# Attention: the P V matmuls of four units issued together

### What does this kernel compute?

```
xl    = ln(x); q, k, v = xl @ wq + bq, xl @ wk + bk, xl @ wv + bv      # rotary factors on q and k
probs = softmax(q k^T / sqrt(64))                                      # per head, 1024 x 1024
att   = probs @ v
x     = x + att @ wo
x     = x + gelu-like MLP(ln(x))                                       # hidden width 512
# after two layers: x = ln(x + attention part), then x = ln(x + 16 experts, top 4, and a shared one)
```

### Which lines change?

The call of `attend` behind every unit is replaced by a loop that runs behind every fourth unit and issues the four calls r = 0 to 3 of the quarter in a row. The four calls of the last quarter of the last block, which come after the attention loop, are as before.

```
+BURST = 4
...
                     transpose_probs(n, u, 1)
-                    if u >= 4:
-                        attend(n, par, u // 4 - 1, u % 4)
-                    elif has_c:
-                        attend(n - 1, 1 - par, QUARTERS - 1, u)
+                    for r in range(u % 4 - BURST + 1, u % 4 + 1) if u % BURST == BURST - 1 else ():
+                        if u >= 4:
+                            attend(n, par, u // 4 - 1, r)
+                        elif has_c:
+                            attend(n - 1, 1 - par, QUARTERS - 1, r)
                     for item in items[len(early):]:
                         stage_c(n - 1, *item)
```

### Where does the old version spend its time?

The page is one execution under the profiler, slowest core; times in us unless marked ns, Lnnn a source line. Parts: engine busy times, 40 slices in busy tenths (PEclk is TensorE's granted clock), DMA queues, the critical chain, the costliest instruction groups (busy, mean ns, idle before and its releaser), DMA issues.

```text
span 837.6 us, 13305 instructions
## 1 busy us (share of the span) xinstructions
PE 798.4 (95%) x4712; PEld 570.7 (68%) x4712; DVE 566.8 (68%) x1354; ACT 517.4 (62%) x938; POOL 187.3 (22%) x204
## 2 busy tenths in 40 slices
PE   5599999999999999999999999999998999999996
PEld 2366667777777777777677777667766676666664
DVE  4455776576477557648756764876597878898874
ACT  2377686677757757776876767687355544444442
POOL 1000100010010001001001100012144457766665
PEclk9699999999999999999999999999999999999998
DMA  4806005004201500420140044000000000000000
GB/s 128 254 4 148 1 20 134 1 1 100 65 1 27 127 1 4 102 51 26 34 118 2 1 103 125 1 14 1 13 1 1 1 25 26 26 0 26 14 14 25
DMA packets 19714, 36.97 MB, mean 44 GB/s; under 512 B 3040, under 2 KB 3616, under 8 KB 19520
## 3 DMA queue, kind: packets, MB, share of 16 engines
q1 hardware_dynamic: 19648, 36.12, 16.6%
HBM read 8.85 MB, written 2.10 MB: 13 GB/s over the span
## 4 chain that ended last, share of the span: by engine, by line
PE 81%; DVE 11%; issue 3%; ACT 3%; DMA 1%; POOL 1%; SPq 0%; POOLq 0%; DVEq 0%; ACTq 0%
PE ob L321 15%; PE tb L310 15%; PE sc L299 13%; PE sc L441 8%; PE mcb L375 7%; PE mcb L369 5%; PE mcb L357 4%; PE mab L341 3%; DVE pt L899 2%; PE mab L345 1%; PE tb L466 1%; PE ob L479 1%; PE ob L482 1%; PE ob L480 1%; DVE score L838 1%
## 5 line engine op out<-in xcount | busy, mean ns | idle before, releaser
L700 DVE TENSOR_REDUCE nmax<-sc 128x1 f32<-128x1024 f32 x128 | 156.6, 1224 | 135.5 <-PE sc L299 135.0
L538 ACT COPY pt<-tb 128x512 f32<-128x512 f32 x256 | 151.1, 590 | 142.7 <-PE tb L310 142.0
L310 PE MATMUL tb<-ident,prob 128*128 128x128 f32 x1024 | 161.0, 280 | 5.1 <-ACT pt L538 4.2
L299 PE MATMUL sc<-kst,qst 128*128 128x512 f32 x512 | 152.4, 420 | 9.4 <-DMA qst<-parts 9.4
L310 PEld LDWEIGHTS tb<-ident,prob 128*128 128x128 f32 x1024 | 115.8, 141 | 60.5 <-issue 37.8
L545 ACT ACTIVATE prob<-sc,nmax 128x1024 f32<-128x1024 f32 x128 | 145.0, 1132 | 8.5 <-DVE nmax L700 8.5
L321 PE MATMUL ob<-pt,v 128*64 128x256 f32 x1024 | 138.1, 391 | 1.2 <-ACT att L551 0.4
L1139 POOL TENSOR_SCALAR ve<-mv 128x4 f32<-128x4 f32 x48 | 15.1, 314 | 524.1 <-DVE mv L710 340.9
L299 PEld LDWEIGHTS sc<-kst,qst 128*128 128x128 f32 x512 | 88.4, 193 | 21.1 <-DMA qst<-parts 9.6
L321 PEld LDWEIGHTS ob<-pt,v 128*64 128x64 f32 x1024 | 62.9, 136 | 41.0 <-issue 22.5
L441 PE MATMUL sc<-kst,qst 128*128 128x512 f32 x256 | 86.8, 420 | 0.0
(11 more groups left out here) (139 smaller groups left out, 1109.7 us busy)
## 6 DMA issues: line engine op xcount, KB each, us to landing
qst<-parts SPq DMA_DIRECT2D x64, 256.0 KB, 4.2
kst<-parts SPq DMA_DIRECT2D x64, 128.0 KB, 2.3
xn<-x_in SPq DMA_DIRECT2D x8, 256.0 KB, 2.9
out<-pt SPq DMA_DIRECT2D x8, 256.0 KB, 2.0
x<-x_in SPq DMA_DIRECT2D x3, 512.0 KB, 6.2
cw<-c_w SPq DMA_DIRECT2D x2, 515.0 KB, 5.2
tab<-tables SPq DMA_DIRECT2D x1, 1024.0 KB, 6.8
tab<-moe_w SPq DMA_DIRECT2D x2, 512.0 KB, 5.5
```

Of the source, the lines that this page charges most:

```text
L299: last = nc.tensor.matmul(sc[h][:, kh * HALF:(kh + 1) * HALF], qst[par][h][:, low, qt * P:(qt + 1) * P], kst[par][h][:, kh * HALF:(kh + 1) ...
L310: last = nc.tensor.transpose(tb[:, i * P:(i + 1) * P], prob[h][:, kt * P:(kt + 1) * P], ident[:])
L538: nc.scalar.copy(pt[q % 2][:, h, 4 * fill:4 * fill + 4, (qt % 2) * P:(qt % 2 + 1) * P], tb[:].rearrange("p (k c) -> p k c", c=P)).then_inc ...
L700: nc.vector.tensor_reduce(nmax[:, u % 4:u % 4 + 1], sc[h][:], AX.X, ALU.max, negate=True).then_inc(max_done, 1)
```

### How fast was the old version?

| | before |
|---|---|
| time, median of 3 runs | 841.14 us |
| span of the profiled execution | 837.6 us |
| TensorE matmul busy | 798.4 us, 95% |
| TensorE weight load busy | 570.7 us, 68% |
| VectorE busy | 566.8 us, 68% |
| ScalarE busy | 517.4 us, 62% |
| chain that ended last | PE 81%, DVE 11%, issue 3%, ACT 3% |
| its lines | ob L321 15%, tb L310 15%, sc L299 13%, sc L441 8% |

### What was expected?

The prediction took TensorE, busy 95% of the span, as the bound where the change acts. From 841 us it added 63 us of waits for the copy and took off 15 us for the bursts: 889 us, range 866 to 904.

### Faster or slower?

New time over old: 1.0629, so slower.

The kernel after takes 892.88 us (median of 4 runs, 890.75 to 893.64) against 839.81 us before (4 runs): a ratio of 1.0629, 95% interval 1.0602 to 1.0656. The profiled execution's span went from 837.6 to 891.8 us.

What follows compares the result with a forecast made beforehand.

Steps and rivals of the forecast that it cites:

- The mechanism: Between a unit's second transposes and the next unit's first: P V matmuls hide ScalarE's copy out of tb, 0.8 to 1.0 us.
- nine units of a block lose 0.8 to 1.0 us each: Units with nothing else behind the second transposes: TensorE waits for the copy, say 0.88 us each, 63 us over 8 blocks.
- nothing is lost where another item stands behind the second transposes: Units 4, 5 and 10 of a block: another item stands in the gap, so no loss was counted.
- the bursts give back 15 us: P V matmuls, 32 in a row: 3.60 us against 4.08 us in four groups, about 15 us back over 31 bursts.
- The sum: Whole kernel: 841 + 63 - 15 = 889 us.
- The way to a time that is not slower: At tb, ScalarE runs ahead, its copy ending before TensorE asks: 826 us; faster by over 0.5% 0.03, within 0.5% 0.03.

### Why was the prediction right?

The forecast was 889 us, and 892.88 us were measured. The main cause of the slowdown is TensorE waiting for ScalarE to copy the transposed probabilities out of the one PSUM bank that all transposes share: these waits rose from 4.2 us (6 times) to 65.2 us (85 times), in a span that grew by 54.2 us. Before the change, a unit's P V matmuls ran on TensorE just while the copy ran. Once they were gathered behind every fourth unit, the gap was empty in most of the others, and the gathered matmuls still had to be done.

- The mechanism held. In a unit without an MLP item the transposes used to start 0.14 us after the copy had ended, and start 0.15 us after it now that they wait for it, so the P V matmuls had covered the copy almost exactly. The P V matmuls moved alone to another place in the unit, without gathering them, left the same gap empty and gave 926.17 us (one run) against 839.87 us before. With a second bank for three units of seven blocks, the gathered kernel came down from 892.88 to 876.12 us, and 17.3 us of these waits went.
- That nine units of a block lose 0.8 to 1.0 us each, counted as 0.88 and 63 us in all, held. Unit 8, with a projection and an MLP item, took 4.52 us with its P V matmuls, from its first transposes to those of the next unit, and takes 4.33 us without them: 1.02 us of work taken out gave back 0.19 us, so 0.83 us were lost. Over all 72 such units the trace gives 61.7 us, 0.86 us each. The idle part of such a loss is mostly 0.77 us. The work taken out was counted as 1.03 and 1.02 us; the two places it was read from give 1.06 and 1.01 us from start to start, and the mean of the 124 groups before the change is 1.02 us.
- That nothing is lost where another item stands behind the second transposes (units 4, 5 and 10) failed for two of the three. In the timeline after, these are units 4 and 5 of a block:

```profile
350.09 0.79 ACT L579 ACTIVATE xl<-mcb,cw 128x512 f32<-128x512 f32 x1
...
350.76 0.38 ACT L553 COPY att<-ob 128x256 f32<-128x256 f32 x1
351.01 1.14 ACT L547 ACTIVATE prob<-sc,nmax 128x1024 f32<-128x1024 f32 x1
...
351.24 1.13 PE L358 MATMUL mcb<-wo,att 64*128 64x128 f32 x8
...
352.11 0.61 ACT L540 COPY pt<-tb 128x512 f32<-128x512 f32 x1
...
352.87 0.63 PE L311 MATMUL tb<-ident,prob 128*128 128x128 f32 x4 [0.50 <-ACT pt L540]
...
355.87 0.66 PE L311 MATMUL tb<-ident,prob 128*128 128x128 f32 x4
...
357.16 0.96 PE L370 MATMUL mcb<-xl2r,w1r 128*128 128x512 f32 x3 [0.63 <-DVE x L754]
```

  In unit 4 the output projection is too short a cover: ScalarE there also has a normalization of the MLP's input (0.79 us) and the copy of the attention (0.38 us) ahead of the exponential, so the transposes' copy comes later and TensorE waits 0.50 us. In unit 5 the item left in the gap itself waits for VectorE, which the P V matmuls had hidden as well (0.63 us). Over seven blocks these are 7 x 1.13 = 7.9 us of idle time that the sum did not have, and 8.3 us from unit to unit. In unit 10 nothing was lost; 1.0 us more came back there, over seven blocks, than the P V matmuls had taken.
- That the bursts give back 15 us held: 3.60 us against 4.08 in four groups, 31 times. TensorE's busy time fell by 11.7 us only. In the gaps left empty nothing overlaps the last 0.07 us of a group of transposes any more (P V used to start 0.53 us into a group of 0.60 us); 72 times this is some 5 us, an estimate.
- The sum by the trace: 65.9 us more idle time, less 11.7 us of busy time, is 54.2 us. From unit to unit it is 61.7 us in the nine units and 8.3 us in units 4 and 5, less 1.0 us in unit 10 and 14.9 us in the bursts: 54.1 us, where the forecast had 48. That it came within 4 us of the measured time is in part luck: the nine units lost 1.7 us less than counted, and the kernel before took 839.81 us and not 841.
- The way to a time that is not slower, ScalarE running ahead, did not come: the copy cannot start before the transposes that fill its bank, and in the units with MLP activations ScalarE has nothing in hand. With the second bank in units 12 to 14 of seven blocks, six of which have MLP activations there, 16.4 us of the waits for the copy went, but only 6.9 us of time came back, as ScalarE was then busy 10.47 of 10.83 us.

The Trainium skill ("Perfetto Trace Analysis", section "Matmuls") advises that independent matmul groups rotate through different PSUM banks, so that the evacuation of one overlaps the next group's matmuls. The runs agree where ScalarE had time to spare (16.8 us back with 17.3 us of waits gone; it was busy 6.72 of 10.93 us in units 0 to 2 of the gathered kernel), and only by two fifths where it had not (6.9 us back with 16.4 us of waits gone).

### What carries over to other kernels?

On an engine that is busy 95% of the time, a piece of work can still be almost free where it stands, because it covers another engine's turn in a loop; moved elsewhere it costs its time again. Before moving it, compare the end of the covered transfer with the start of what waits for it, here 0.1 to 0.3 us apart in units of 3.0 and 4.2 us, and look at every unit, also those that seem covered by something else. A second buffer closes such a gap only as far as the engine that empties it has time left.

### What did the runs show of the hardware?

- P V matmuls in one row of 32 took 3.60 us, in rows of 16 1.88 us (310.52 to 312.40 us of the trace with bursts of two units), in rows of 8 1.02 us: 112, 117 and 128 ns each. Rows of 32 for rows of 8 give back 31 x 0.48 = 15 us in this kernel, which the waits (61.0 us more) outweigh four times.
- A gap costs more than the idle time that the profile prints: with the gap alone the span grew by 86.8 us, the waits for the copy by 70.3 us and TensorE's busy time by 13.0 us, for the same matmuls.
- TensorE's granted clock stayed at 1.00, the upper of its two levels, in the stretches of the gathered kernel that were read, although it idled 0.77 us in most units: from 312.21 to 322.58 us it was busy 8.07 of 10.37 us.
